# The carry between tiles of a segmented sum: from a second TensorE product to a one-row VectorE addition

### What is the reference?

```
# layer 0 (attention)
amax = jax.ops.segment_max(a, dst, num_segments=n)
...
den = jax.ops.segment_sum(ex, dst, num_segments=n)
alpha = ex / (den[dst] + 1e-16)
...
agg = jax.ops.segment_sum(alpha * h, dst, num_segments=n)
# layers 1 and 2 add by dst, layer 3 by src
agg_v = jax.ops.segment_sum(mid_v, edge_dst, num_segments=n) * inv_nn
```

### Which lines change?

In every layer, the matrix CAR and its product are dropped. The rows of a tile are numbered anew so that the sum of the tile's last run lands in partition 0 (and the run that would have been there lands in partition 127). VectorE then adds that row, times a 0/1 factor from JOINS, to the first message row of the next tile before the SEL product of that tile. In layers 1 to 3 the four additions stand between the other VectorE work; in layer 0 all four stand between the messages and the P products of the next group. In layer 0 the rescaling keeps one partition, and one small product is added that spreads the last maximum of the group. The renumbering is done once in the setup.

```diff
@@ TensorE
 def sum_rows(i, u, q):
     to = O[:, q, MAT[L]:MAT[L] + MW[L]]
-    pe.matmul(to, SEL[:, u, q, :], MSG[:, u, q, 0:MW[L]], start=True, stop=False, skip_group_check=True)
-    if q:
-        on(pe, "a_sum", L, i, u, per=Q, k=q - 1)
-        prev = M[:, u, q - 1, 0:MW[L]]
-    else:
-        prev = M[:, 1 - u, Q - 1, 0:MW[L]] if L else MPS[:, 0:MW[L]]
-    pe.matmul(to, CAR[:, u, q, :], prev, start=False, stop=True, skip_group_check=True).then_inc(sems["p_sum"], 1)
+    on(pe, "d_join", L, i, u, per=Q, k=q)
+    pe.matmul(to, SEL[:, u, q, :], MSG[:, u, q, 0:MW[L]], start=True, stop=True, skip_group_check=True).then_inc(sems["p_sum"], 1)
...
-                pe.matmul(F[3][:, 16:16 + H], MB[heads, 0:1].to_broadcast([H, P]), unit, start=True, stop=True, skip_group_check=True).then_inc(sems["p_mc"], 1)
+                pe.matmul(F[3][:, 16:16 + H], MB[heads, 0:1].to_broadcast([H, P]), unit, start=True, stop=True, skip_group_check=True)
+                pe.matmul(F[3][:, 16 + H:16 + 2 * H], MB[heads, GRP - 1:GRP].to_broadcast([H, P]), unit, start=True, stop=True, skip_group_check=True).then_inc(sems["p_mc"], 1)
@@ ScalarE
 def sum_rows(i, u, q):
-    on(act, "p_sum", L, i, u, per=Q, k=q)
+    if q < Q - 1:
+        on(act, "d_join", L, i, u, per=Q, k=q + 1)
+    else:
+        on(act, "p_sum", L, i, u, per=Q, k=q)
     act.copy(M[:, u, q, 0:MW[L]], O[:, q, MAT[L]:MAT[L] + MW[L]]).then_inc(sems["a_sum"], 1)
@@ VectorE
-                dve.tensor_tensor(CAR[:, u, :, :], cols, CARRY[:, tables, tiles].unsqueeze(2).broadcast_to([P, Q, P]), ALU.is_equal).then_inc(sems["d_car"], 1)
+            def join(i, u, q):
+                n = MW[L]
+                if q:
+                    on(dve, "p_sum", L, i, u, per=Q, k=q - 1)
+                    sum_before = O[0:1, q - 1, MAT[L]:MAT[L] + n]
+                elif L:
+                    on(dve, "d_v1", L, i, u)
+                    before(dve, "a_sum", L, i, u, per=Q)
+                    sum_before = M[0:1, 1 - u, Q - 1, 0:n]
+                else:
+                    on(dve, "d_mps", L, i, u)
+                    on(dve, "d_msg", L, i, u)
+                    sum_before = MPS[0:1, 0:n]
+                first_row = MSG[0:1, u, q, 0:n]
+                dve.scalar_tensor_tensor(first_row, sum_before, JOINS[0:1, tables, bass.ds((i * 2 + u) * Q + q, 1)], first_row,
+                                         ALU.mult, ALU.add).then_inc(sems["d_join"], 1)
@@ VectorE, body of layers 1 to 3
                 vectors(MSG[:, u, :, sw:sw + V3], i, u, 1, 0, sw + V, L in L12, L in CROSS)
+                join(i, u, 0)
                 if more:
                     j, v = i + u, 1 - u
                     silu(j, v)
-                    scalar_products(j, v)
+                    join(i, u, 1)
+                    first_products(j, v)
+                    join(i, u, 2)
+                    join(i, u, 3)
+                    vector_products(j, v)
@@ VectorE, body of layer 0
                 messages(i, u)
+                for q in range(Q):
+                    join(i, u, q)
                 if more:
                     scalar_products(j, v)
                     cross_products(j, v)
```

More of the change, by code:

```diff
@@ L152, in build @@
         G = sb("G", [P, 2, Q, TW])
-        MC = sb("MC", [P, 2, Q, H])
+        MC = sb("MC", [P, 2, Q + 2, H])
         ENDS = sb("ENDS", [P, ET])
@@ L158, in build @@
         LAST = sb("LAST", [P, 2, ET])
-        CARRY = sb("CARRY", [P, 2, ET])
+        JOINS = sb("JOINS", [1, 2, ET])
         ROW_TO = sb("ROW_TO", [P, 2, ET], I32)
@@ L203, in build @@
         last2 = tmp("last2", [HP, 2, 2 * P])
-        carry2 = tmp("carry2", [HP, 2, 2 * P])
+        joins2 = tmp("joins2", [HP, 2, 2 * P])
         link2 = tmp("link2", [HP, 2 * P])
@@ L234, in build @@
         SEL = tmp("SEL", [P, 2, Q, P])
-        CAR = tmp("CAR", [P, 2, Q, P])
         KN = tmp("KN", [P, 2, Q])
@@ L302, in build @@
         events(ALL, "p_xts", "p_xtv", "p_hs", "p_hv", "p_wab", "p_w3", "p_out", "p_sum",
-               "a_xts", "a_xtv", "a_s2", "a_v", "a_sum", "d_p1", "d_p3", "d_car", "d_er",
+               "a_xts", "a_xtv", "a_s2", "a_v", "a_sum", "d_p1", "d_p3", "d_sel", "d_join", "d_er",
                "d_tb1", "d_v1", "l_dot", "d_dt")
@@ L308, in build @@
         events((3,), "d_sq", "l_rn", "d_rhat")
-        events(CROSS, "p_w5", "d_p5", "a_dx1", "l_c1", "d_w1")
+        events(CROSS, "p_w5", "d_p5", "d_w1")
         events(ZERO, "p_xtd", "a_xtd", "d_mean", "d_cent", "a_sq", "d_st", "d_var", "l_rstd", "d_xn", "l_rb",
@@ L312, in build @@
                "p_ta", "p_tv", "a_ta", "a_tv", "d_mf", "d_mb", "p_mc",
-               "a_mc", "d_sub", "a_exp", "d_res", "a_res", "d_mps", "p_out2", "a_hs", "d_hs", "a_dx2",
-               "l_c2", "d_tb2", "d_w2", "d_v2", "d_msg", "d_rden", "d_mn",
+               "a_mc", "d_sub", "a_exp", "d_res", "a_res", "d_mps", "p_out2", "a_hs", "d_hs",
+               "d_tb2", "d_w2", "d_v2", "d_msg", "d_rden", "d_mn",
                "p_fs", "p_fv", "a_fs", "a_fv", "p_g", "a_g")
@@ L576, in prep_vector @@
             dve.tensor_tensor(prev_eq[:, :, :], here, key2[:, :, 0:2 * P], ALU.is_equal).then_inc(run_step, 1)
-            dve.memset(carry2[:, :, :], -1.0).then_inc(run_step, 1)
+            dve.memset(joins2[:, :, :], 0.0).then_inc(run_step, 1)
             dve.wait_ge(run_step, ROW_STEPS["equal"])
-            dve.scalar_tensor_tensor(row_to2[:, :, :], next_eq[:, :, :], BIG, here, ALU.mult, ALU.add).then_inc(run_step, 1)
+            for r in range(2):
+                next2 = next_eq[:, r, :].rearrange("p (h n) -> p h n", h=2)
+                here2 = key2[:, r, 1:2 * P + 1].rearrange("p (h n) -> p h n", h=2)
+                to2 = row_to2[:, r, :].rearrange("p (h n) -> p h n", h=2)
+                for to, at in ((slice(1, P - 1), slice(1, P - 1)), (slice(0, 1), slice(P - 1, P)), (slice(P - 1, P), slice(0, 1))):
+                    ins = dve.scalar_tensor_tensor(to2[:, :, to], next2[:, :, at], BIG, here2[:, :, at], ALU.mult, ALU.add)
+            ins.then_inc(run_step, 1)
             dve.memset(same_tile[:, :, :], 0.0).then_inc(run_step, 1)
@@ L588, in prep_vector @@
             place4 = place2[:, :, :].rearrange("p r (h n) -> p (r h) n", h=2)
-            dve.scalar_tensor_tensor(place4, same_tile[:, :, :].rearrange("p r (h n) -> p (r h) n", h=2), 1.0,
-                                     con[0:HP, K_IOTA:K_IOTA + P].unsqueeze(1).broadcast_to([HP, 4, P]), ALU.subtract, ALU.mult).then_inc(run_step, 1)
+            same3 = same_tile[:, :, :].rearrange("p r (h n) -> p (r h) n", h=2)
+            dve.tensor_scalar(place4[:, :, 0:1], same3[:, :, 0:1], 1.0, float(P - 1), ALU.subtract, ALU.mult)
+            dve.memset(place4[:, :, P - 1:P], 0.0)
+            dve.scalar_tensor_tensor(place4[:, :, 1:P - 1], same3[:, :, 1:P - 1], 1.0,
+                                     con[0:HP, K_IOTA + 1:K_IOTA + P - 1].unsqueeze(1).broadcast_to([HP, 4, P - 2]), ALU.subtract, ALU.mult).then_inc(run_step, 1)
             dve.wait_ge(run_step, ROW_STEPS["parts"])
@@ L596, in prep_vector @@
             dve.wait_ge(run_step, ROW_STEPS["scan"])
-            last4 = last2[:, :, :].rearrange("p r (h n) -> p r h n", h=2)
             prev4 = prev_eq[:, :, :].rearrange("p r (h n) -> p r h n", h=2)
-            carry4 = carry2[:, :, :].rearrange("p r (h n) -> p r h n", h=2)
-            dve.scalar_tensor_tensor(carry4[:, :, :, P - 1:P], last4[:, :, :, 0:1], -1.0, prev4[:, :, :, 0:1], ALU.add, ALU.mult).then_inc(run_step, 1)
+            joins4 = joins2[:, :, :].rearrange("p r (h n) -> p r h n", h=2)
+            dve.tensor_copy(joins4[:, :, :, 0:1], prev4[:, :, :, 0:1]).then_inc(run_step, 1)
             dve.tensor_scalar(link2[:, :], prev_eq[:, 0, :], 1.0, -NEG, ALU.subtract, ALU.mult).then_inc(run_step, 1)
-            dve.wait_ge(run_step, ROW_STEPS["link"])
-            dve.tensor_scalar(carry4[:, :, :, P - 1:P], carry4[:, :, :, P - 1:P], -1.0, -1.0, ALU.mult, ALU.add).then_inc(run_step, 1)
             dve.wait_ge(turned, 1)
@@ L608, in prep_vector @@
                 dve.tensor_scalar(LAST[:, r, :].rearrange("p (t h) -> p t h", h=2), pairs[:, 0, :, :], -1.0, None, ALU.mult).then_inc(tables_ready, 1)
-                dve.tensor_copy(CARRY[:, r, :].rearrange("p (t h) -> p t h", h=2), pairs[:, 1, :, :])
+                dve.tensor_copy(JOINS[:, r, :].rearrange("p (t h) -> p t h", h=2), pairs[0:1, 1, :, :])
                 dve.tensor_copy(ROW_TO[:, r, :].rearrange("p (t h) -> p t h", h=2),
@@ L670, in prep_tensor @@
             pe.matmul(F[3][:, V:2 * V], W("vst2"), W("wg"), start=True, stop=True).then_inc(setup_done["pe"], 1)
-            pe.wait_ge(run_step, ROW_STEPS["link"] + 1)
+            pe.wait_ge(run_step, ROW_STEPS["link"])
             pe.sem_inc(gate, 1)
@@ L676, in prep_tensor @@
                     n = slice(h * P, (h + 1) * P)
-                    for k, src in enumerate((last2, carry2)):
+                    for k, src in enumerate((last2, joins2)):
```

(38 more changed lines are left out.)

### What does the profiler show before the change?

How to read it: one execution, slowest core, us unless ns; L and a number is a source line. 1 busy time by engine, 2 the same in 40 slices (tenths; PEclk the granted TensorE clock), 3 DMA queues, 4 the chain that set the end, 5 groups by cost and what they waited for, 6 DMA issues and landing times.

```text
span 6106.2 us, 104002 instructions
## 1 busy us (share of the span) xinstructions
PE 4533.0 (74%) x25080; PEld 3497.3 (57%) x25080; DVE 4255.9 (70%) x12496; ACT 2593.6 (42%) x6202; POOL 4221.4 (69%) x6461
## 2 busy tenths in 40 slices
PE   7788647777777774007999877689987768888676
PEld 3577636666666663004666577556656755555676
DVE  8888748888888885555666599744437755555687
ACT  0355413333333332443334377544436743333576
POOL 1477646666666664886777588788867867777587
PEclk6999968888888886558999888799999889999888
DMA  9644421111111113992222277522228842222687
GB/s 419 209 110 110 91 33 40 39 38 39 39 39 37 39 39 93 279 277 67 61 63 60 75 246 254 177 72 72 70 79 264 267 133 71 71 71 67 206 267 225
DMA packets 662849, 749.14 MB, mean 123 GB/s; under 512 B 272149, under 2 KB 505843, under 8 KB 656104
## 3 DMA queue, kind: packets, MB, share of 16 engines
q1 hardware_dynamic: 563560, 583.00, 31.9%
q0 software_dynamic: 99200, 165.16, 9.8%
HBM read 454.36 MB, written 311.60 MB: 125 GB/s over the span
## 4 chain that ended last, share of the span: by engine, by line
POOL 31%; PE 24%; issue 23%; DVE 9%; DMA 5%; SPq 4%; ACT 3%; POOLq 1%; DVEq 0%; ACTq 0%
POOL sb_XG L807 6%; POOL sb_RS L1736 4%; POOL agg_dst L888 4%; PE ps_f L923 4%; POOL agg_src L888 3%; SPq L440 3%; DMA sb_GN<-agg_dst 2%; PE ps_o L1003 2%; PE ps_o L997 2%; PE ps_o L986 2%; POOL sb_DOT L817 2%; POOL sb_SQ L1726 2%; POOL sb_RST L845 2%; POOL sb_RS L1730 1%; PE ps_o L982 1%
## 5 line engine op out<-in xcount | busy, mean ns | idle before, releaser
L1689 ACT ACTIVATE sb_XI<-sb_XI,sb_NM,sb_RS 128x160 f32<-128x160 f32 x1600 | 701.6, 509 | 361.0 <-POOL sb_NM L1738 360.1
L1174 ACT COPY sb_M<-ps_o 128x192 f32<-128x192 f32 (+2 forms) x800 | 244.7, 306 | 860.6 <-PE ps_o L1003 857.6
L997 PEld LDWEIGHTS ps_o<-sb_MSG,sb_SEL 128*128 128x128 f32 x1600 | 307.3, 218 | 440.9 <-issue 440.9
L997 PE MATMUL ps_o<-sb_MSG,sb_SEL 128*128 128x192 f32 (+2 forms) x1600 | 452.5, 369 | 112.9 <-issue 96.3
L888 POOL DMA_INDIRECT agg_dst<-sb_M,sb_IDX x400 | 412.9, 1032 | 148.6 <-issue 131.8
L807 POOL DMA_INDIRECT sb_XG<-x_a,sb_A x400 | 415.8, 1040 | 131.3 <-issue 116.0
L1640 PE MATMUL ps_f<-sb_con,sb_XI 128*128 128x128 f32 x1200 | 214.4, 307 | 326.5 <-DMA sb_GN<-agg_dst 201.6
L1736 POOL TENSOR_TENSOR sb_RS<-sb_RS,sb_con 128x4 f32<-128x4 f32 x400 | 422.7, 1057 | 33.4
L1651 PE MATMUL ps_o<-sb_w,sb_NTa 128*128 128x160 f32 (+1 forms) x2400 | 434.7, 334 | 2.7 <-ACT sb_NTz L1677 2.7
L1003 PE MATMUL ps_o<-sb_M,sb_CAR 128*128 128x192 f32 (+2 forms) x1500 | 416.9, 362 | 17.6 <-ACT sb_M L1174 0.2
L1310 DVE TENSOR_TENSOR sb_P<-ps_f,sb_S 128x512 f32<-128x512 f32 x200 | 137.9, 690 | 417.0 <-PE ps_f L923 417.0
(11 more groups left out here) (252 smaller groups left out, 13782.2 us busy)
## 6 DMA issues: line engine op xcount, KB each, us to landing
x_a<-sb_XI SPq DMA_DIRECT2D x200, 328.0 KB, 2.5
sb_XI<-x_a SPq DMA_DIRECT2D x200, 328.0 KB, 3.3
sb_GN<-agg_dst SPq DMA_DIRECT2D x200, 320.0 KB, 4.0
agg_dst<-sb_zeros SPq DMA_DIRECT2D x25, 1536.0 KB
agg_src<-sb_zeros SPq DMA_DIRECT2D x25, 1536.0 KB
sb_GN<-agg_dst SPq DMA_DIRECT2D x100, 384.0 KB, 3.8
sb_GN<-agg_src SPq DMA_DIRECT2D x100, 384.0 KB, 3.8
sb_XI<-x_in SPq DMA_DIRECT2D x100, 328.0 KB, 3.6
```

The source lines that it names most:

```text
L997: pe.matmul(to, SEL[:, u, q, :], MSG[:, u, q, 0:MW[L]], start=True, stop=False, skip_group_check=True)
L1689: ins = act.activation(XI[:, v, q, 0:C], XI[:, v, q, 0:C], ACT.Identity, scale=RS[:, b, q:q + 1], bias=NM[:, b, q:q + 1])
```

### How fast was the old version?

| what | before |
|---|---|
| median of 3 runs | 6099.92 us (6098.67 to 6102.46) |
| the profiled execution, its own time | 6107.98 us |
| its span | 6106.2 us |
| busy: TensorE (PE) | 4533.0 us, 74% |
| busy: VectorE (DVE) | 4255.9 us, 70% |
| busy: GpSimd (POOL) | 4221.4 us, 69% |
| busy: ScalarE (ACT) | 2593.6 us, 42% |
| mean granted clock of TensorE | 0.873 of full speed |
| products with SEL (L997) | 1600 matmul instructions, 452.5 us busy |
| products with CAR (L1003) on M | 1500 matmul instructions, 416.9 us busy |

### Did it help?

The kernel now needs 3.2% more time.

| | before | after |
|---|---|---|
| median | 6101.19 us (6098.67 to 6104.42, 4 runs) | 6295.34 us (6295.27 to 6304.39, 4 runs) |
| ratio after / before | | 1.032, 95% interval 1.0307 to 1.0334 |
| profiled execution, its span | 6106.2 us | 6302.5 us |
| TensorE busy | 4533.0 us | 4407.2 us |
| VectorE busy | 4255.9 us | 4405.6 us |

The account below looks back on a forecast made before the run. It took layer 0 to be lengthened by VectorE standing inside the chain of sums, with GpSimd waiting behind it: 6100 + 160 (50 groups of about 3.2 us) - 10 (layers 1 and 3) = 6250 us, range 6165 to 6320.

Parts of the forecast that it names:

- The length of the chain hardly changes: Layer 0, sums over four tiles: product plus VectorE addition (0.392 us) replaces product (0.92) plus ScalarE copy (about 0.3), chain about as long.
- 4.5 us before the P products may begin: Layer 0, per group: four additions and three products between them hold VectorE, 4 x 0.37 + 3 x (0.92 + 0.1).
- VectorE saves 0.68 and 0.76 us: Layer 0, per group: VectorE no longer builds the carry matrix (0.68 us) or waits for the last sum (0.76 us).
- This lies on the path: Layer 0: the 3.1 us delay reaches GpSimd, waiting 2.04 us for VectorE's normalised rows; its dot products release the next group.
- A further small product ahead of the maxima, some 0.2 us: Layer 0, TensorE: an added small product lengthens each group by some 0.2 us, to about 3.2 us in all.
- 5 to 15 us less in layers 1 and 3, nothing in layer 2: TensorE loses carry products and a 0.38 us wait, first addition delays about 0.4 us; in layer 2 GpSimd sets the pace.
- The strongest way to the other side: VectorE's former waits absorb short additions at TensorE's higher clock; layers 1 and 3 give 0.5 us a group; about 6050; faster 0.07.

### Why was the prediction right?

The prediction was 6250 us, 6165 to 6320; measured were 6295.34 us. In layer 0, which makes up nearly all of the loss, its mechanism held, and its sizes were off in two terms that point the same way. What it said of layers 1 and 3 failed in sign, and that cost it about 30 us.

**The main cause.** In layer 0 the four additions stand on VectorE in front of the P products, and each but the first needs a TensorE product that needs the addition before. VectorE works in order, so it stands idle inside the chain for 3.2 us a group (154.7 us in 48 groups) and everything behind the P products (VectorE's multiplications for the next group) comes later. Layer 0 grew by 182 of the 196 us of the span. Two runs show it from two sides. The old kernel, with its carry products and no addition, but with VectorE made to wait for the third sum ahead of the P products, took 6266.5 us beside 6097.2: the wait alone brings 169 us. The changed kernel with all four additions in their place, but reading a row that is ready in place of the sum before (the carry inside a group is left out), took 6134.5 us: without the chain of waits 157 of the 182 us of layer 0 are gone. Slower outputs of TensorE (its products of P with the weights) are not the cause: an instruction of 192 columns took a middle 326 ns where 169 us were lost, as in the old kernel, and 527 where 37 were lost, as in the changed one.

**"The length of the chain hardly changes."** It said that a step of product and addition is about as long as one of product and copy. Measured: 1.49 us a step for 1.30, since the addition takes 0.38 us where ScalarE's copy takes 0.30, and the two hand-overs of a step take 0.19 where they took 0.09. TensorE's product was 0.92 us in both. For what sets the end after the change this was harmless, but not for what lies behind it: TensorE's own path, from the messages to the end of the next group's outputs, grew too. When the additions were spread between the P products and the variances, VectorE's wait for the sums fell from 154.7 to 24.3 us and the time stayed at 6292.7 us; the wait had turned into waits for the logits and the maxima, which follow TensorE. With the fourth addition not held back by the variances it was 6279.2 us, a ratio of 1.0307 to the old kernel and within the noise of the 1.0322 of the other spread order. So the wait of VectorE is enough for the loss, and taking most of it away by order alone wins nearly nothing. In one group of that last order, TensorE's path had grown by 2.4 us: 0.6 in the chain and 1.8 in the outputs, which ran at a granted clock of 0.56 in place of 0.87. What would be left of this path at the higher clock is open.

**"4.5 us before the P products may begin."** Measured per group: 3.22 us of waits for sums, 0.21 us ahead of the first addition and 1.50 us of additions, 4.9 us. Of the 0.4 us too few, 0.16 lie in the steps (the hand-overs, set at 0.1 us a step, took 0.19), and 0.21 in the wait ahead of the first addition, which the sum left out.

**"VectorE saves 0.68 and 0.76 us."** The first is right: CAR took 0.68 us a group. The second was one row taken for all: VectorE waited for the last sum in 17 of 48 groups, 0.20 us a group on the mean. These two terms together are worth 0.95 us a group, 47 us. The further small product that it put ahead of the maxima (0.2 a group) didn't show, and all other waits together got 0.32 us shorter, so of the 47 some 22 were left, and layer 0 measured 182 us in place of 160. That these partly cancelled was luck.

**"This lies on the path."** The delay was to reach GpSimd by the normalised rows, for which it had waited. It reached it earlier, by the variances, which stand right behind the P products on VectorE: GpSimd's wait for them (the end of each row, before and then after) rose by 159 us in 49 groups, 3.25 us a group, while its wait for the normalised rows fell from 79.5 to 63.9 us. Its wait ahead of the scatters rose as well, from 64.8 to 116.9 us.

```profile
L845 POOL TENSOR_TENSOR sb_RST<-sb_STAT,sb_con 128x16 f32<-128x16 f32 x49 | 160.4, 3273 | 236.2 <-DVE sb_STAT L1374 236.2
```

```profile
L850 POOL TENSOR_TENSOR sb_RST<-sb_STAT,sb_con 128x16 f32<-128x16 f32 x49 | 151.3, 3088 | 395.5 <-DVE sb_STAT L1400 395.5
```

**"A further small product ahead of the maxima, some 0.2 us."** It isn't to be seen: the wait for the maxima fell, from 90.7 to 65.0 us in 48 groups. The product is there, 0.36 us in its row. In the groups that were read, the four transposes at the head of that stretch took 0.62 us after, and 1.07 and 0.61 before, so the clock level moves more here than the product; that was not tried by itself.

**"5 to 15 us less in layers 1 and 3, nothing in layer 2."** It counted what TensorE saves by the dropped carry products as a saving of layers 1 and 3. This failed in sign. Layer 1 took 3.8 us more, layer 2 6.5, layer 3 11.9. That is more than scatter in layers 1 and 3: the six profiled kernels with additions took 672.6 to 675.0 us and 685.1 to 686.8 us there, the old kernel and the one with the wait alone 670.7 and 671.6, and 673.9 and 674.9. In layer 2 it is less clear (591.4 to 595.2 beside 587.0 and 590.0). TensorE lost the carry products as foreseen, but that was not what ends last there. In layer 3 it is GpSimd: in 650 us of that layer before the change it was busy for 510.8, and its idle time between its DMA instructions (108.1) and ahead of the two rows below (35.0) fills the rest. Its dot product got longer:

```profile
L822 POOL TENSOR_TENSOR sb_DOT<-sb_XG,sb_ER 128x384 f32<-128x384 f32 x47 | 83.3, 1772 | 26.9 <-DVE sb_ER L1287 26.9
L841 POOL TENSOR_TENSOR sb_KN<-sb_SM,sb_con 128x4 f32<-128x4 f32 x47 | 49.6, 1056 | 10.9 <-DVE sb_SM L1277 9.8
```

Before, the same rows had 1598 ns on the mean and 7.5 us idle. The dot product's 174 ns more are 8.5 us in 49 groups. The 9.8 us of the second row are one single wait near the start of the layer (6.8 before), 3.0 us more. Together that is 11.5 of the 11.9. No run undid this in layer 3, so that part is read from the rows alone; for layer 1 no cause is shown.

**The strongest way to the other side**, that VectorE's former waits absorb short additions at TensorE's higher clock, didn't come. An addition over one partition costs 0.38 us, as one over 128, and most products of the chain that were read took 0.92 us, at the lower level, as the old chain's did (granted clock 0.50 from 1518 to 1523 us).

**What is open.** TensorE's granted clock in layer 0 fell from 0.86 to 0.80, and in the kernels with spread additions the outputs took 6.5 us in place of 4.7. How much of the spread kernels' time goes with the clock alone was not separated: small products that kept TensorE busy in its waits left the clock at 0.80 and the time at 6301.0 us in the changed kernel's own order, and at 6285.7 us with spread additions. In the changed kernel's own order VectorE has no wait for the logits, so longer outputs aren't what ends last there, which fits the run without the chain, where long outputs went with a loss of only 37 us. What the chain itself would take at the higher clock was not tried.

### What carries over to other kernels?

When a serial chain crosses two engines that work in order, put into it the engine that has nothing else to do meanwhile: here ScalarE's copy (0.30 us) cost nearly as much a step as VectorE's addition (0.38), but VectorE had the next group's products waiting behind it. An operation over one partition isn't a small one; it pays for its row length, and in a chain for two hand-overs as well. Before moving work off a path, look for the second path of about the same length: 130 us of waits were filled here, and the time stayed where it was (ratio 1.0322 for 1.032).

### What did the runs show of the hardware that was not expected?

A chain that passes between TensorE and VectorE spent 0.19 us a step in hand-overs: from the end of a product at 1633.07 to the addition at 1633.23, and from the addition's end to the next product about 0.04 us. In the old chain, between TensorE and ScalarE, it was 0.09 us a step. TensorE's granted clock fell with longer waits even when its products were unchanged (0.86 to 0.80 in layer 0 with one wait added on VectorE), and filling its waits of 0.58 us with small float products down to 0.26 us did not bring the higher level back.

In layer 3, GpSimd's dot product took 1.80 us when VectorE built SEL at the same time:

```profile
5514.31 1.80 POOL L822 TENSOR_TENSOR sb_DOT<-sb_XG,sb_ER 128x384 f32<-128x384 f32 x1 [0.56 <-DVE sb_ER L1287]
5514.74 0.68 DVE L1308 TENSOR_TENSOR sb_SEL<-sb_con,sb_LAST 128x512 f32<-128x512 f32 x1
```

In layer 2 of the kernel before, with no such overlap in the row that was read, it took 0.85 us. The Trainium skill, in "GPSIMD Engine Reference", section "Specifications", says that GpSimd shares its SBUF interfaces with VectorE and that VectorE instructions with two SBUF inputs contend; the building of SEL has two, and the row agrees. But the overlap doesn't say which of the two is held up. In layer 3 of the kernel before, SEL began 0.4 us behind the start of the dot product in 48 of 49 groups: in 23 of them the dot product took 0.84 us and SEL some 0.95, and in 23 others, in turn with them, SEL took its 0.68 us and the dot product, beside SEL and CAR, 2.40. After the change it is the dot product that is held up in 46 of 49 groups.
